# Attention with routing: router logits from eight more columns of the v and output projections instead of from turned y, and roots on ScalarE

### What is the reference?

```python
def _layer_norm(x, g, b):
    mu = jnp.mean(x, axis=-1, keepdims=True)
    var = jnp.mean(jnp.square(x - mu), axis=-1, keepdims=True)
    return (x - mu) * jax.lax.rsqrt(var + EPS) * g + b
...
def _moe(x, Wg, W1, b1, W2, b2):
    xf = x.reshape(S * B, D)
    logits = xf @ Wg.T
    idx = jnp.argmax(logits, axis=-1)
    out = jnp.zeros_like(xf)
    for e in range(E):
        m = (idx == e)[:, None].astype(xf.dtype)
        h = jax.nn.relu(xf @ W1[e] + b1[e])
        out = out + m * (h @ W2[e] + b2[e])
    return out.reshape(S, B, D)
y = _layer_norm(x + _mha(x, Wqkv, bqkv, Wo, bo), g1, be1)
z = _layer_norm(y + _moe(y, Wg, W1, b1, W2, b2), g2, be2)
# around the two blocks
x = x + _layernorm(_L0_attn_ref(_layernorm(x), ...))
x = x + _layernorm(_L0_ffn_ref(_layernorm(x), ...))
```

### Which lines change?

The logits are no longer formed from the normalized y. With the mean of the folded router weights taken out of them beforehand, they are a product of the unnormalized residual, scaled by its 1/deviation. So the router weights become eight more columns of the v projection (which gives the part of x) and, multiplied with the output weights, eight more columns of the output projection (the part of the attention). VectorE adds the two parts, and GpSimd scales them and adds a constant. Turning y, its copy and the logit matmuls go. The two reciprocal roots of a group, which GpSimd made by a power, are made by ScalarE with Ln and Exp, and VectorE forms the shift. The products of four tiles with 136 columns need two PSUM banks, so the output projection takes the bank of the scores too. Choosing, ranks, placing and the scatter come four slots sooner, and so do both tables; the expert tiles keep their slots.

```diff
-    ps_s, ps_to, ps_ot, ps_p = banks[0:4]
-    a0, a1, a2, a3 = banks[4:8]
+def attention(nc, sem, carrier, banks, pairs, sel, ident, half_neg, w, shared, x1, v_rows, routed, expert_loads, sb, arena, front, S):
+    ps_s, ps_p, ps_to, ps_ot = banks[0:4]
+    a1 = banks[4]
+    a0, a2 = banks[6:8]
+    o_pair, v_pair = pairs[0], pairs[2]
+    WIDE = D + EXPERTS
...
+    def wide(pair):
+
+        return pair[:, :, 0:2 * WIDE].rearrange("p h (i d) -> p h i d", i=2)
...
-                pe.wait_ge(S["v_copied"], j)
+                pe.wait_ge(S["lx_ready"], j)
             pe.matmul(a1[:, :], w["wqk"][:, D:2 * D], xT[:, :], start=True, stop=True).then_inc(S["k_projected"], 1)
 
         def project_v(j):
             pe.wait_ge(S["k_copied"], HEADS * (j + 1))
             for i in range(GT):
-                mm = pe.matmul(a1[:, i * D:(i + 1) * D], xT[:, i * P:(i + 1) * P], w["wqk"][:, 2 * D:3 * D],
+                mm = pe.matmul(wide(v_pair)[:, i // 2, i % 2, :], xT[:, i * P:(i + 1) * P], w["wqk"][:, 2 * D:],
...
+            if j >= 3:
+                pe.wait_ge(S["lsum_ready"], j - 2)
...
         def project_o(j):
             pe.wait_ge(S["oT_copied"], j + 1)
+            if j == 0:
+                pe.wait_ge(S["w1_folded"], EXPERTS)
+            pe.wait_ge(S["max_subtracted"], min(j + 3, GROUPS))
             if j >= 1:
-                pe.wait_ge(S["r1_ready"], j)
+                pe.wait_ge(S["lsum_ready"], j)
             for i in range(GT):
-                mm = pe.matmul(ps_p[:, i * D:(i + 1) * D], oT[:, i, :], w["wo"][:, :], start=True, stop=True)
+                mm = pe.matmul(wide(o_pair)[:, i // 2, i % 2, :], oT[:, i, :], w["wo"][:, :], start=True, stop=True)
             mm.then_inc(S["attn_projected"], 1)
-
-        def turn_y(j):
...
-        def logits(j):
...
+        def fold_gate(part):
+            if part == 0:
+                pe.wait_ge(S["gap_chain"], 3)
+                pe.matmul(a2[:, 0:EXPERTS], part_of_d[:, :].broadcast_to([P, P]), gate[:, :], start=True, stop=True)\
+                  .then_inc(S["weights_summed"], 1)
+                return
+            pe.wait_ge(S["gap_chain"], 4)
+            centred = w["wqk"][:, 3 * D:]
+            pe.matmul(a2[:, EXPERTS:2 * EXPERTS], w["wo_rows"][:, :], centred, start=True, stop=True)
+            pe.matmul(a2[:, 2 * EXPERTS:3 * EXPERTS], w["norm1"][:, 2:3].broadcast_to([P, P]), centred,
+                      start=True, stop=True)
+            pe.matmul(a2[:, 3 * EXPERTS:4 * EXPERTS], w["norm1"][:, 1:2].broadcast_to([P, P]), w["wg"][:, :],
+                      start=True, stop=True)
+            for i in range(GT):
+                mm = pe.matmul(wide(v_pair)[:, i // 2, i % 2, D:], xT[:, i * P:(i + 1) * P], centred,
+                               start=True, stop=True)
+            mm.then_inc(S["weights_summed"], 1)
...
-            for j in due(s, 17):
-                turn_y(j)
-            for j in due(s, 19):
-                logits(j)
             for j in later(s, -5, 1):
                 turn_x(j)
-            for j in due(s, 21):
+            for j in due(s, 17):
                 ranks(j)
-            if s in (55, 56):
-                early_table(s - 55)
-            if s == 59:
+            if s in (51, 52):
+                early_table(s - 51)
+            if s == 55:
                 early_table(2)
-            if s in (83, 84):
-                late_table(s - 83)
-            if s == 87:
+            if s in (79, 80):
+                late_table(s - 79)
...
+        def root(out, var, s_out, before):
+            act.activation(out[:, :], var, ACT.Ln, bias=eps1[:, 0:1]).then_inc(s_out, 1)
+            act.wait_ge(s_out, before + 1)
+            act.activation(out[:, :], out[:, :], ACT.Exp, scale=-0.5).then_inc(s_out, 1)
+
+        def b_root(j):
+            act.wait_ge(S["b_stats"], 2 * j + 2)
+            act.wait_ge(S["gap_chain"], 3)
+            act.wait_ge(S["b_normed"], j)
+            root(rstd, mv[:, :, 1], S["b_rstd"], roots(j))
+
+        def r1_root(j):
+            act.wait_ge(S["r1_stats"], 2 * j + 2)
+            if j >= 1:
+                act.wait_ge(S["r1_normed"], j)
+                act.wait_ge(S["lg_ready"], 2 * (j - 1) + 1)
+            root(rstd1, mv1[:, :, 1], S["r1_rstd"], 3 * j)
...
-        def copy_yT(j):
-            act.wait_ge(S["y_transposed"], j + 1)
-            if j >= 1:
-                act.wait_ge(S["logits_ready"], j)
-            act.activation(yT[:, :], a3[:, :], ACT.Identity, bias=1.0).then_inc(S["yT_copied"], 1)
...
-            for j in due(s, 18):
-                copy_yT(j)
             for j in later(s, -6, 2):
                 b_norm(j)
+            for j in later(s, -10, 2):
+                b_root(j)
+            for j in due(s, 12):
+                r1_root(j)
...
-            if j >= 1:
-                dve.wait_ge(s_root, 2 * j)
-            dve.wait_ge(s_bn, 2 * j + 2)
-            dve.tensor_scalar(var_eps[:, :], mean_var[:, :, 1], EPS, None, ALU.add)
-            dve.tensor_scalar(less_mean[:, :], mean_var[:, :, 0], -1.0, None, ALU.mult).then_inc(s_var, 1)
...
+        def less_mean(out, mean, root, s_out, before, s_used, j):
+            dve.wait_ge(s_out, before + 2)
+            dve.wait_ge(s_used, j)
+            dve.scalar_tensor_tensor(out=out[:, :], in0=mean, scalar=-1.0, in1=root[:, :],
+                                     op0=ALU.mult, op1=ALU.mult).then_inc(s_out, 1)
...
-            dve.tensor_tensor(vs[:, j % 2, :, :], a1[:, :].rearrange("p (w d) -> p w d", w=GT),
-                              w["rows"][:, 0, :].unsqueeze(1).broadcast_to([P, GT, D]), ALU.add).then_inc(S["v_copied"], 1)
+            for h in range(2):
+                i = dve.tensor_tensor(vs[:, j % 2, 2 * h:2 * h + 2, :], wide(v_pair)[:, h, :, 0:D],
+                                      w["rows"][:, 0, :].unsqueeze(1).broadcast_to([P, 2, D]), ALU.add)
+            i.then_inc(S["v_copied"], 1)
+
+        def logits_of_x(j):
+            if j == 0:
+                dve.wait_ge(S["weights_summed"], 2)
+                dve.wait_ge(S["gap_chain"], 6)
+            if j >= DEEP:
+                dve.wait_ge(S["lsum_ready"], j - DEEP + 1)
+            for h in range(2):
+                i = dve.tensor_tensor(lx[:, j % DEEP, 2 * h:2 * h + 2, :], wide(v_pair)[:, h, :, D:],
+                                      consts_l[:, 0:1, :].broadcast_to([P, 2, EXPERTS]), ALU.add)
+            i.then_inc(S["lx_ready"], 1)
...
-            dve.tensor_tensor(r1[:, j % 2, :, :], ps_p[:, :].rearrange("p (w d) -> p w d", w=GT), xb[:, j % DEEP, :, :],
-                              ALU.add).then_inc(S["r1_ready"], 1)
+            for h in range(2):
+                i = dve.tensor_tensor(r1[:, j % 2, 2 * h:2 * h + 2, :], wide(o_pair)[:, h, :, 0:D],
+                                      xb[:, j % DEEP, 2 * h:2 * h + 2, :], ALU.add)
+            i.then_inc(S["r1_ready"], 1)
+
+        def logits_of_o(j):
+            dve.wait_ge(S["lx_ready"], j + 1)
+            if j >= 2:
+                dve.wait_ge(S["lg_ready"], 2 * (j - 2) + 1)
+            for h in range(2):
+                i = dve.tensor_tensor(lsum[:, j % 2, 2 * h:2 * h + 2, :], wide(o_pair)[:, h, :, D:],
+                                      lx[:, j % DEEP, 2 * h:2 * h + 2, :], ALU.add)
+            i.then_inc(S["lsum_ready"], 1)
...
-            dve.tensor_tensor(hot[:, :, :], eqr[:, :, :], rmax[:, :].unsqueeze(2).broadcast_to([P, GT, EXPERTS]),
-                              ALU.is_equal).then_inc(chain, 1)
-            dve.wait_ge(chain, c * j + 5)
-            dve.tensor_copy(hot_h[:, :, :], hot[:, :, :]).then_inc(S["one_hot"], 1)
+            dve.tensor_tensor(hot_h[:, :, :], eqr[:, :, :], rmax[:, :].unsqueeze(2).broadcast_to([P, GT, EXPERTS]),
+                              ALU.is_equal).then_inc(S["one_hot"], 1)
...
+                logits_of_x(j)
             for j in due(s, 11):
                 residual(j)
+                logits_of_o(j)
                 r1_stats(j)
-            for j in due(s, 20):
+            for j in due(s, 13):
+                r1_shift(j)
+            for j in later(s, -9, 2):
+                b_shift(j)
+            for j in due(s, 16):
                 choose(j)
-            for j in due(s, 22):
+            for j in due(s, 18):
...
-        def root(out, var_eps, less_mean, shifted, s_var, s_out, s_used, j):
...
+        def scale_logits(j):
+            pool.wait_ge(S["lsum_ready"], j + 1)
+            pool.wait_ge(S["r1_rstd"], 3 * j + 2)
+            if j >= 2:
+                pool.wait_ge(S["one_hot"], j - 1)
+            pool.tensor_tensor(lg[:, j % 2, :, :], lsum[:, j % 2, :, :],
+                               rstd1[:, :].unsqueeze(2).broadcast_to([P, GT, EXPERTS]), ALU.mult).then_inc(S["lg_ready"], 1)
+            pool.wait_ge(S["lg_ready"], 2 * j + 1)
+            pool.tensor_tensor(lg[:, j % 2, :, :], lg[:, j % 2, :, :],
```

(131 more changed lines are left out.)

88 lines of the change are left out of this document (30 added, 58 removed).

### What did one profiled run look like?

How to read it: one execution, slowest core, us unless ns; L and a number is a source line. 1 busy time by engine, 2 the same in 40 slices (tenths; PEclk the granted TensorE clock), 3 DMA queues, 4 the chain that set the end, 5 groups by cost and what they waited for, 6 DMA issues and landing times. The chain is left out here.

```text
span 1211.5 us, 28498 instructions
## 1 busy us (share of the span) xinstructions
PE 1093.4 (90%) x8578; PEld 904.9 (75%) x8578; DVE 1050.4 (87%) x1974; ACT 1031.6 (85%) x2201; POOL 904.7 (75%) x684
## 2 busy tenths in 40 slices
PE   6799999999999999999999999887899998989990
PEld 2488787887878878788787887876466666989990
DVE  4699999999999999999999999996678887577773
ACT  4999999999999999999999999894488885678883
POOL 6599888898887979889798898985436775554555
PEclk9999999999999999999999999998899998999995
DMA  2333333333332333333334233341465556787650
GB/s 80 87 99 97 107 93 106 103 105 101 95 111 90 102 104 94 109 92 105 100 93 117 81 109 92 111 143 58 133 164 141 158 149 179 247 243 238 226 174 25
DMA packets 149316, 147.24 MB, mean 122 GB/s; under 512 B 46704, under 2 KB 99506, under 8 KB 149198
## 3 DMA queue, kind: packets, MB, share of 16 engines
q1 hardware_dynamic: 143854, 133.24, 38.2%
q0 software_dynamic: 5344, 12.63, 3.0%
HBM read 103.44 MB, written 23.17 MB: 105 GB/s over the span
## 5 line engine op out<-in xcount | busy, mean ns | idle before, releaser
L1016 POOL TENSOR_TENSOR cm<-rows_or_blocks 128x1024 f32<-128x1024 f32 x256 | 605.2, 2374 | 120.7 <-DVE rows_or_blocks L862 115.8
L862 DVE TENSOR_TENSOR_SCAN rows_or_blocks<-abuf,hstate,bank_pair 128x512 f32<-128x512 f32 x512 | 613.9, 1260 | 26.9 <-ACT abuf L694 11.4
L475 PE MATMUL bank_pair<-ident,cm 128*128 128x128 f32 x2048 | 256.0, 273 | 3.9 <-POOL cm L1016 3.9
L475 PEld LDWEIGHTS bank_pair<-ident,cm 128*128 128x128 f32 x2048 | 230.2, 141 | 4.6 <-POOL cm L1016 4.6
L455 PE MATMUL bank_pair<-ident,ub 128*128 128x128 f32 x1024 | 145.4, 279 | 33.8 <-ACT ub L705 18.6
L694 ACT ACTIVATE abuf<-delta,aneg 128x512 f32<-128x512 f32 x256 | 166.2, 709 | 2.2 <-DVE rows_or_blocks L862 2.0
L694 ACT ACTIVATE abuf<-xg_or_delta,aneg 128x512 f32<-128x512 f32 x256 | 166.2, 709 | 0.5 <-DVE rows_or_blocks L862 0.5
L455 PEld LDWEIGHTS bank_pair<-ident,ub 128*128 128x128 f32 x1024 | 114.3, 141 | 69.2 <-DVE rows_or_blocks L862 31.2
L372 PE MATMUL bank_pair<-xnT,rows_or_blocks 128*128 128x512 f32 x256 | 125.4, 607 | 1.0 <-ACT halo L627 1.0
L2219 POOL DMA_INDIRECT out<-res,tokens x71 | 73.7, 1037 | 63.8 <-DVE res L2190 46.1
L705 ACT ACTIVATE ub<-vs_or_uT,bT 128x256 f32<-128x256 f32 x256 | 108.5, 496 | 0.2
(11 more groups left out here) (283 smaller groups left out, 2055.0 us busy)
## 6 DMA issues: line engine op xcount, KB each, us to landing
rows_or_blocks<-c_rows SPq DMA_DIRECT2D x256, 256.0 KB, 3.3
w_of_tile<-w SPq DMA_DIRECT2D x71, 256.0 KB, 2.6
rows_or_blocks<-routed SPq DMA_DIRECT2D x71, 128.5 KB, 2.5
xin<-in_x SPq DMA_DIRECT2D x16, 256.0 KB, 3.7
xres<-in_x SPq DMA_DIRECT2D x16, 256.0 KB, 3.7
x_rows<-x1t SPq DMA_DIRECT2D x16, 256.0 KB, 3.6
xg_or_delta<-x_rows SPq DMA_DIRECT2D x16, 256.0 KB, 3.8
v_rows<-vs_or_uT SPq DMA_DIRECT2D x16, 256.0 KB
```

Of the source, the lines that this page charges most:

```text
L475: mm = pe.matmul(ps_y[j // 2][:, (j % 2 * CH + c) * P:(j % 2 * CH + c + 1) * P], cm[:, n % CM_RING, c, j * P:(j + 1) * P], ident[:, :], is ...
L862: dve.tensor_tensor_scan(hbuf[:, n % RING, c, :], abuf[:, n % RING, c, :], ps_bx[n % 2 * CH + c][:, :], hstate[:, bass.ds(g * (NST * CH) + ...
L1016: pool.tensor_tensor(cm[:, n % CM_RING, :, :], hbuf[:, n % RING, :, :], c, ALU.mult).then_inc(s_cm, 1)
```

### What were the times without the change?

| | us |
|---|---|
| median of 3 runs (lowest, highest) | 1212.84 (1211.41, 1214.95) |
| the profiled execution, its own time | 1213.28 |
| span of the profiled execution | 1211.5 |
| one group in the steady attention stage (q projections of two groups, at 940.42 and 950.59) | 10.17 |
| busy in 910 to 950 of 40 us: TensorE, VectorE, ScalarE, GpSimd | 37.71, 34.85, 35.88, 25.78 |
| busy in 1030 to 1070 of 40 us: TensorE, VectorE, ScalarE, GpSimd | 38.61, 25.19, 26.41, 20.48 |

### Did it help?

The edit hardly moved the run time (+0.31%).

The changed kernel takes 1216.58 us (median of 21 runs, 1214.45 to 1222.58), the kernel before 1213.07 us on the same chips (1208.17 to 1216.42, 21 runs). The ratio is 1.0031, with a 95% interval of 1.0020 to 1.0043: slower by 0.3%, some 4 us, where 9 us less were forecast. Single executions differ by several us: the profiled one of the changed kernel took 1219.12 us. So the kernel was profiled a second time, in an execution of 1216.89 us, and both traces are used.

The account below looks back on a forecast made before the run. ScalarE was taken to lead the steady attention groups and TensorE the overlap with the expert tiles. The terms -1 - 6 - 2 - 1 = -10, plus 1 for preparation, gave -9 us: 1204 us, range 1195 to 1214.

Parts of the forecast that it names:

- preparing the folded weights: Larger preparation of the folded router weights: counted as 1 us added, rounding the sum of -10 up to -9 us.
- TensorE's saved work: Beside the expert tiles, about five groups no longer turn y or form logits: 5 x 1.6 = 8 us, 6 counted.
- ScalarE's account of a group: Steady attention stage: yT copy gone, two roots added, r1's in the q wait: -0.1 us per group, about -1 over twelve.
- The rival of the prediction: Steady groups: bank shared by scores and output projection stretches each 0.9 us, 12 us in all, near 1215; slower given 0.12.
- the earlier slots: Tables and scatters four slots sooner: 2 us off waits after the late table, 1 us for earlier first tiles.

### Why was the prediction wrong?

The forecast was 9 us less than 1213 us, by 8 us of TensorE work gone beside the expert tiles (counted as 6), 3 us by earlier tables and scatters, 1 us in the steady groups, less 1 us for preparing the folded weights. The kernel became 0.31% slower.

**Two costs that were counted as next to nothing made the kernel slower, each about as large as the whole loss: preparing the folded router weights, and the roots on ScalarE.** With the preparation left out and all else kept, the kernel took 1213.1 us, 0.9999 of the kernel before, where the changed kernel had 1.0031 and, measured again, 1.0025: 3.2 to 3.9 us. With the roots back on GpSimd it took 1213.2 us, 0.9998: 3.3 to 4.0 us. **The largest single miss is the gain that should have outweighed them, TensorE's saved work: 6 us counted, 1 to 2 us measured.** Set against the forecast, the preparation is 2 to 3 us more than counted, the groups about 4, and TensorE 4 to 5.

**The preparation, counted as 1 us, costs 3 to 4.** The folding is small, but it stands in TensorE's queue ahead of the first transposes of the attention stage, and x of group 1 is turned at 858.21 us instead of 850.79. Half of that is waiting: VectorE's scaling of the router weights, eight columns, took 3.14 us, beside two memsets of GpSimd, the second of which ends at 854.26 us, where the scaling ends too. The kernel before has a copy of 3.20 us in that place, and nobody waited for it. That length stood in the trace before, with GpSimd's memsets beside it. The other half, from 854.35 to 858.21 us, is a chain of small matmuls with a VectorE step between. Of the 7.4 us 5.0 are left at the q projection of group 2 (5.9 in the second trace): before the change TensorE stood idle in that stretch for 2.6 us, waiting for the experts' first weights, and now it does not. Without the preparation that projection is at 870.12 us, 4.4 to 5.3 us earlier; in that execution the whole stage began 0.9 to 1.1 us earlier, so 3.5 to 4.1 us are the preparation's.

The Trainium skill, page SBUF — State Buffer, section Who interferes with whom, says that VectorE in a mode of two ports and GpSimd share one pair of ports, and that whichever issues second blocks until the other is done. The traces agree in part. Both long operations began 0.4 us after the start of a memset of GpSimd; by that sentence they would have waited some 1.4 us, to the end of that memset, and they lasted until the end of the next one. Without the preparation a copy of 128x8 values that began 0.1 us after the start of a memset did end with that memset (853.38 to 855.10 us). No run here took the memsets away, so this reason is argued and not shown.

**ScalarE's account of a group was 0.3 us too low.** The forecast took the copy of yT away (0.60 us), added a root of 0.48 us and put the other root into ScalarE's wait for q; that made -0.1 us. A group took 10.36 us instead of 10.17. The other root did fit into the wait: from the copy of xT to the copy of q it is 1.80 us before (949.96 to 951.76) and after (967.44 to 969.24). That wait was 0.76 us in the steady groups of the kernel before (6.8 us in nine), not up to 1.06, and is 0.3 now. The first root did not come at the sum of its two operations. From the start of xn to the start of pk the timeline of ScalarE has 1.54 us before, and 2.18 us after, 0.64 us for the root, with its waits for xn's end and between Ln and Exp. Taking the copy of yT out gave back 0.61 us (from pr to xn 1.15 us before, 0.54 after), and the step from pk to pT became 0.12 us longer, whose reason was not looked for. In twelve groups the change lost 2.8 us. With the roots back on GpSimd the groups took 10.20 us: ScalarE then had 0.6 us less to do than before the change and still gained nothing, since VectorE, with its small operations of before, filled those 10.20 us. The rival of the prediction, a handoff between scores and the wide output projection that stretches each group by 0.9 us, did not come in the changed kernel: the wait of the scores for VectorE was 0.3 us of a TensorE that had time. It was 1.2 us with the roots on GpSimd, where VectorE sets the time.

ScalarE in the changed kernel, from the timeline, 962 to 968 us (start, length, line; L1541 is pr, L1482 xn, L1487 and L1489 a root, L1509 pk, L1548 pT):

```profile
962.56 0.63 ACT L1541 ACTIVATE pr<-sub 128x512 f32<-128x512 f32 x1
...
963.10 1.63 ACT L1482 ACTIVATE xn_or_u<-xg_or_delta,b_shift,b_rstd 128x128 f32<-128x128 f32 x4
...
964.85 0.30 ACT L1487 ACTIVATE b_rstd<-b_mv,b_eps 128x4 f32<-128x4 f32 x1
...
965.17 0.20 ACT L1489 ACTIVATE b_rstd<-b_rstd 128x4 f32<-128x4 f32 x1
965.28 1.63 ACT L1509 ACTIVATE pk<-r,b_shift,b_rstd 128x128 f32<-128x128 f32 x4
...
966.94 0.60 ACT L1548 ACTIVATE pT<-bank_pair 128x512 f32<-128x512 f32 x1
```

And in the kernel before, the same step (L1516 is pr, L1537 the copy of yT, L1477 xn, L1486 pk, L1523 pT):

```profile
945.25 0.63 ACT L1516 ACTIVATE pr<-sub 128x512 f32<-128x512 f32 x1
...
945.91 0.60 ACT L1537 ACTIVATE yT<-bank_pair 128x512 f32<-128x512 f32 x1
...
946.40 1.64 ACT L1477 ACTIVATE xn_or_u<-xg_or_delta,b_shift,b_rstd 128x128 f32<-128x128 f32 x4
...
947.94 1.64 ACT L1486 ACTIVATE pk<-r,b_shift,b_rstd 128x128 f32<-128x128 f32 x4
...
949.48 0.58 ACT L1523 ACTIVATE pT<-bank_pair 128x512 f32<-128x512 f32 x1
```

**TensorE's saved work: 6 us counted, 1 to 2 measured.** That TensorE was busy 38.6 of 40 us in the kernel before was taken as that most of what is taken off it comes back; this is the step that failed by most. With work of that kind put back into the changed kernel as idle matmuls the time rose by 0.10 to 0.16%, 1.2 to 1.9 us, although TensorE was then busy 38.2 of 40 us again. Without it TensorE was busy 35.1 of those 40 us, and the rest went to waits. The intervals of the two times overlap, so even 1 us is not certain, but 6 us are excluded. The amount was high too: between the first and the 29th tile the kernel before has 5.9 us of this work, of three to four groups and not of five, and 4.7 us were put back there. The test was made in the changed kernel; in the kernel before, where TensorE waited less, the work may have been worth more. At the entrance, 1017 to 1036 us, the chain is the sync engine's queue, which issues loads at about 0.5 us each, and then the rows themselves; that the queue bounds the tiles, there or further on, was not tried.

**The size of the earlier slots was right, but in part by luck.** They were counted as 3 us, 2 of them by shorter waits after the late table. With choosing, scatters and both tables in their old slots the changed kernel took 1220.19 us, ratio 1.0065 instead of 1.0025 to 1.0031: 4 to 5 us, with an interval of some 3 us on either side. But against the kernel before, the waits at the late table only moved, from the 24th to 26th tile to the 19th to 22nd: from the 18th to the 29th tile it is 26.38 us before and 27.15 and 25.67 us after. The traces show the tiles' entrance 0.6 us earlier by the slots and the stretch from the 9th to the 18th tile 1.6 us shorter; where the rest comes from stays open, since from the first to the 29th tile two executions of the changed kernel differ by 3 us.

With the terms as measured the sum is about +4 us for the preparation, +2.8 for twelve groups, 1 to 2 less for TensorE and 4 to 5 less for the slots, which gives 0 to +2; +3 to +4 was measured, and the interval of the slots' term alone covers the difference. The runs are not simply additive: with the preparation left out and the roots on GpSimd together the kernel took 1210.9 us, ratio 0.9989, which is 5.1 us below the changed kernel beside it (4.4 us by the ratios) and not the 6.5 to 8 us of the two alone. One reason is seen at the start of the stage: with both undone, TensorE waits 3.21 us for the experts' weights, and group 2 comes no earlier (870.32 us) than with the preparation alone left out.

### What carries over to other kernels?

A few small operations at a seam between stages are priced by who queues behind them in program order, at the lengths that the trace shows for that place, not by their size. Before counting work taken off a busy engine, look at what else is within some per cent of setting the time: a TensorE busy 38 of 40 us gave back 1 to 2 of 6 us, and with ScalarE made 0.6 us lighter VectorE held a group at the same 10.2 us. A two-step operation put into a full in-order engine costs its dependent waits too: 0.64 us here for 0.50 us of work.

### What did the runs show of the hardware?

A VectorE operation on 128x8 values took 3.14 us beside two memsets of GpSimd, and a copy of 128x128 values in the kernel before 3.20 us in the same place, each ending with the second memset. A 128x1 operation at 850.95 us took 0.15 us beside the first memset, and a 128x8 subtraction at 854.98 us, with one operand in PSUM, 0.16 us beside the third. Eight more columns on a matmul of 128 columns cost little: 290 and 289 ns instead of 286 and 284 ns each, as means from 860 to 1040 us.
